# A mixture of experts whose biases move from TensorE to VectorE

**Profile.** One profiled execution on the slowest core, in us unless ns is written; L12 is line 12 of the kernel. 1 busy time (PEld: TensorE's weight loads), 2 busy tenths in 40 slices (PEclk: granted clock), 3 DMA queues, 4 the chain that ended last, 5 costly groups with the idle time before them and its releaser, 6 DMA issues. The chain is left out here.

```text
span 1660.0 us, 31227 instructions
## 1 busy us (share of the span) xinstructions
PE 1498.7 (90%) x10778; PEld 1336.0 (80%) x10778; DVE 963.3 (58%) x1700; ACT 673.2 (41%) x1389; POOL 744.4 (45%) x558
## 2 busy tenths in 40 slices
PE   5899999996999999997459999999995999999987
PEld 4799999996999889997448888888884788777776
DVE  5544444442888885435767776777774322276635
ACT  3355555554666663333123333333332311133354
POOL 3444445554777771101247666776773300022123
PEclk9899999997999999997569999999997799999978
DMA  6233334445544440002503444444335100031001
GB/s 216 71 129 117 118 128 141 140 163 208 189 153 153 153 170 22 2 2 86 199 17 50 124 124 121 119 84 93 51 50 140 44 1 0 4 75 37 2 8 45
DMA packets 98932, 155.49 MB, mean 94 GB/s; under 512 B 20657, under 2 KB 70466, under 8 KB 97758
## 3 DMA queue, kind: packets, MB, share of 16 engines
q1 hardware_dynamic: 85150, 134.58, 23.7%
q0 software_dynamic: 13632, 18.91, 7.1%
HBM read 112.28 MB, written 41.18 MB: 92 GB/s over the span
## 5 line engine op out<-in xcount | busy, mean ns | idle before, releaser
L1432 POOL DMA_INDIRECT m_sums<-x_y,m_ids x71 | 114.6, 1613 | 54.2 <-issue 19.2
L1427 POOL TENSOR_TENSOR x_af<-x_gu,x_sg 128x512 f32<-128x512 f32 x71 | 96.6, 1360 | 68.9 <-DVE x_gu L1506 59.9
L914 DVE TENSOR_TENSOR hl<-hf,hh 128x256 fp32r<-128x256 f32 x152 | 126.4, 832 | 0.2 <-ACT hh L883 0.2
L380 POOL TENSOR_TENSOR e_lo<-e_raw,e_hi 128x512 fp32r<-128x512 f32 x48 | 60.5, 1284 | 145.4 <-ACT e_hi L600 145.4
L948 DVE TENSOR_TENSOR hf<-bank,ge 128x256 f32<-128x256 f32 x152 | 63.9, 421 | 105.0 <-ACT ge L890 103.3
L1450 ACT ACTIVATE x_hi<-bank 128x256 fp32r<-128x256 f32 x71 | 27.3, 384 | 232.2 <-PE bank L1382 232.2
L890 ACT ACTIVATE ge<-bank 128x256 f32<-128x256 f32 x152 | 58.4, 384 | 151.5 <-PE bank L727 151.3
L358 POOL TENSOR_TENSOR qk<-rc,rs 128x512 f32<-128x512 f32 x64 | 81.1, 1278 | 69.8 <-DVE rs L665 68.6
L725 PE MATMUL bank<-ring,x_hi 128*128 x284 | 112.1, 395 | 0.0
L727 PE MATMUL bank<-ring,x_lo 128*128 x284 | 111.8, 394 | 0.0
L726 PE MATMUL bank<-ring,x_hi 128*128 x284 | 111.0, 391 | 0.0
(11 more groups left out here) (381 smaller groups left out, 4789.1 us busy)
## 6 DMA issues: line engine op xcount, KB each, us to landing
ring<-m_split SPq DMA_DIRECT2D x8, 3072.0 KB
m_split<-e_hi SPq DMA_DIRECT2D x48, 256.0 KB, 3.4
m_split<-e_lo SPq DMA_DIRECT2D x48, 256.0 KB, 3.8
w0s<-in_c_Wi SPq DMA_DIRECT2D x11, 1024.0 KB, 7.5
w1s<-in_c_Wi SPq DMA_DIRECT2D x11, 1024.0 KB, 7.5
w2s<-in_c_Wo SPq DMA_DIRECT2D x11, 1024.0 KB, 5.6
wsub<-in_c_wT SPq DMA_DIRECT2D x32, 256.0 KB, 3.3
e_raw<-in_m_guT SPq DMA_DIRECT2D x32, 256.0 KB, 4.4
```

Of the source, the lines that this page charges most:

```text
L380: pool.tensor_tensor(e_lo[n % 3][:, :], e_raw[n % 3][:, :], e_hi[n % 3][:, :].bitcast(F32), ALU.subtract).then_inc(e_los, 1)
L914: dve.tensor_tensor(hl[m % LAG][:, :], hf[m % 2][:, :], hh[m % LAG][:, :].bitcast(F32), ALU.subtract).then_inc(b_hl, 1)
L1427: pool.tensor_tensor(af[b % 2][:, :], gu[b % 2][:, :], sg[b % 2][:, :], ALU.mult).then_inc(x_a, 1)
L1432: pool.indirect_dma_start(scr[3], bass.IndirectOffsetOnAxis(ap=ids[:, b:b + 1], axis=0), y[b % 2][:, :], None, bounds_check=N + P - 1, com ...
```

**Timings so far.**

| | before |
|---|---|
| time, median of 3 runs | 1660.55 us (1658.51 to 1662.86) |
| time of the profiled execution | 1661.82 us |
| span of the profiled execution | 1660.0 us |
| granted TensorE clock, mean | 0.941 |
| PE busy | 1498.7 us, 90% |
| DVE busy | 963.3 us, 58% |
| POOL busy | 744.4 us, 45% |
| ACT busy | 673.2 us, 41% |

**Reference program.**

```python
logits = x @ router_weight.T + router_bias
topk_logits, topk_idx = jax.lax.top_k(logits, TOP_K)              # TOP_K = 4 of E = 8
topk_w = jax.nn.softmax(topk_logits)
combine = zeros((N, E)).at[arange(N)[:, None], topk_idx].set(topk_w)
gate_up = jnp.einsum('nd,ejd->nej', x, gate_up_proj) + gate_up_proj_bias    # 256 -> 2 * 512
gate, up = jnp.split(gate_up, 2, axis=-1)
gate = jnp.minimum(gate, 7.0)
up = jnp.clip(up, -7.0, 7.0)
act = (up + 1.0) * gate * jax.nn.sigmoid(1.702 * gate)
out = jnp.einsum('nei,edi->ned', act, down_proj) + down_proj_bias           # 512 -> 256
y = jnp.einsum('ned,ne->nd', out, combine)
# the caller: residual = residual + y
```

**Patch.** The gate and up biases are kept as rows on all 128 partitions for all eight experts (`rowb`), with 1 already added to the up bias, and VectorE adds them when it reads the products from PSUM; it reads the block's expert number into a register for that. The gate is no longer clipped ahead of its sigmoid: ScalarE computes gate * sigmoid(1.702 * gate) in one function, and its result is clipped at the value that it has at 7. VectorE also multiplies the two halves, which took a product on VectorE and one on GpSimd before. The down bias is left out of the blocks; for each token the sum of the down biases by its weights is one product of `db` and the transposed weights, added to the residual `xT` after the last block. The loads of ring slots 1 and 2 move from the end of `mix` to `route`, behind the loads of the bias rows, and a third buffer holds weighed output rows. In `mix` the splitting of the biases goes.

```diff
-def load_ring_bias(sp, scr, e, ringb, m_ring):
-
-    k = e % RING
-    sp.dma_start(ringb[0:2, k, 0:2 * IM].bitcast(F32), scr[1][:, e, :]).then_inc(m_ring[k], 16)
-    sp.dma_start(ringb[0:2, k, 2 * IM:].bitcast(F32), scr[4][:, e, :]).then_inc(m_ring[k], 16)
...
-                sp.wait_ge(g_bias_lo, 2)
-                for k, t in enumerate((bh, bl)):
-                    sp.dma_start(scr[1][k, :, :].rearrange("e (q p) -> (e q) p", p=P), t[:, :].bitcast(F32)).then_inc(g_bias_out, 16)
-                for k, t in enumerate((dbh, dbl)):
-                    sp.dma_start(scr[4][k, :, :], t[:, :].bitcast(F32)).then_inc(g_bias_out, 16)
+                sp.wait_ge(g_bias, 1)
+                sp.dma_start(scr[1].rearrange("e (q p) -> (e q) p", p=P), bt[:, :]).then_inc(g_bias_out, 16)
                 for u in range(U):
                     sp.wait_ge(g_row, u + 1)
                     sp.dma_start(scr[2][2 * u * P:2 * (u + 1) * P, 0:D].rearrange("(t p) d -> p t d", p=P),
                                  row[u % 4][:, :, :]).then_inc(g_out[u % 4], 16)
-                load_ring(sp, scr, 1, ring, m_ring)
-                load_ring(sp, scr, 2, ring, m_ring)
-                sp.wait_ge(g_bias_out, 64)
-                sp.wait_ge(g_bias_zero, 1)
-                for e in range(RING):
-                    load_ring_bias(sp, scr, e, ringb, m_ring)
+                sp.wait_ge(g_bias_out, 16)
...
+                dve.wait_ge(g_gub, 32)
+                ub = gub[:, :].rearrange("p (e q) -> p e q", e=EM)[:, :, JT:]
+                dve.tensor_scalar(ub, ub, 1.0, None, ALU.add).then_inc(g_bias_plus, 1)
...
             @block.sync
             def _(sp):
+                for e in range(EM):
+                    sp.dma_start(rowb[:, e, :], scr[1][e, :].partition_broadcast(P)).then_inc(b_in, 16)
+                load_ring(sp, scr, 1, ring, m_ring)
+                load_ring(sp, scr, 2, ring, m_ring)
                 sp.wait_ge(r_cb, 1)
                 sp.dma_start(scr[2][0:N, D:].rearrange("(t p) e -> p t e", p=P), cb[:, :, :]).then_inc(m_cb, 16)
...
                     mm.then_inc(r_tab, 1)
+                    if k == 0:
+                        pe.wait_ge(r_cb, 1)
+                        for t in range(PAIRS):
+                            mm = pe.transpose(banks[3 + t // 4][0:EM, (t % 4) * P:(t % 4 + 1) * P], cb[:, t, :], ident[:, :])
+                            if t % 4 == 3:
+                                mm.then_inc(r_wt_ready, 1)
...
+                for q in range(NTB):
+                    act.wait_ge(r_wt_ready, q + 1)
+                    act.activation(cbT[:, q * TB:(q + 1) * TB], banks[3 + q][0:EM, :], ACT.Copy).then_inc(r_wt, 1)
...
-                        load_ring_bias(sp, scr, e, ringb, m_ring)
-                    sp.wait_ge(m_ring[e % RING], 48 * (e // RING + 1))
+                    sp.wait_ge(m_ring[e % RING], 16 * (e // RING + 1))
...
                         bank = banks[2 * (b % 2) + r]
-                        pe.matmul(bank[:, :], one[:, :],
-                                  ringb[:, bass.ds(at, 1), r * IM:(r + 1) * IM].rearrange("p s n -> p (s n)"), start=True, stop=False)
                         for k in range(KT):
                             w = [ring[:, bass.ds(at, 1), part, (2 * k + r) * IM:(2 * k + r + 1) * IM].rearrange("p s n -> p (s n)")
                                  for part in range(2)]
-                            mm = mm3(pe, bank[:, :], [x[b % 2][:, k, :] for x in (xh, xl)], w, False, k == KT - 1)
+                            mm = mm3(pe, bank[:, :], [x[b % 2][:, k, :] for x in (xh, xl)], w, k == 0, k == KT - 1)
                     mm.then_inc(x_gu_ready, 1)
...
-                    pe.matmul(banks[6 + b % 2][:, 0:D], one[:, :],
-                              ringb[:, bass.ds(at, 1), 2 * IM:].rearrange("p s n -> p (s n)"), start=True, stop=False)
                     for j in range(JT):
                         w = [ring[:, bass.ds(at, 1), part, 2 * KT * IM + j * D:2 * KT * IM + (j + 1) * D].rearrange("p s n -> p (s n)")
                              for part in range(2)]
-                        mm = mm3(pe, banks[6 + b % 2][:, 0:D], [a[b % 2][:, j, :] for a in (ah, al)], w, False, j == JT - 1)
+                        mm = mm3(pe, banks[6 + b % 2][:, 0:D], [a[b % 2][:, j, :] for a in (ah, al)], w, j == 0, j == JT - 1)
                     mm.then_inc(x_down, 1)
...
+                for n in range(NTB * KT):
+                    t, o = n // KT, n % KT
+                    wait(pe, x_bias, n - 3)
+                    pe.matmul(banks[n % 4][:, :], db[:, o * P:(o + 1) * P], cbT[:, t * TB:(t + 1) * TB],
+                              start=True, stop=True).then_inc(x_bias_ready, 1)
...
-                def product(b):
-                    pool.wait_ge(x_t, b + 1)
-                    pool.wait_ge(x_sg, b + 1)
-                    wait(pool, x_ta_ready, b - 1)
-                    pool.tensor_tensor(af[b % 2][:, :], gu[b % 2][:, :], sg[b % 2][:, :], ALU.mult).then_inc(x_a, 1)
-
                 def add(b):
                     pool.wait_ge(x_y, b + 1)
                     wait(pool, x_z, 16 * b)
-                    pool.indirect_dma_start(scr[3], bass.IndirectOffsetOnAxis(ap=ids[:, b:b + 1], axis=0), y[b % 2][:, :], None,
+                    pool.indirect_dma_start(scr[3], bass.IndirectOffsetOnAxis(ap=ids[:, b:b + 1], axis=0), y[b % YB][:, :], None,
                                             bounds_check=N + P - 1, compute_op=ALU.add).then_inc(x_z, 16)
 
                 for b in range(3):
                     gather(b)
                 for i in range(NBK + 2):
-                    if on(i):
...
-                def sigmoid(b):
-                    act.wait_ge(x_gu, b + 1)
+                def gelu(b):
+                    act.wait_ge(x_ga, b + 1)
                     wait(act, x_a, b - 1)
-                    act.activation(sg[b % 2][:, :], ga[b % 2][:, :], ACT.Sigmoid, scale=SWIGLU_ALPHA).then_inc(x_sg, 1)
+                    act.activation(gl[b % 2][:, :], ga[b % 2][:, :], ACT.Gelu_apprx_sigmoid).then_inc(x_gl, 1)
 
                 def weighed(b):
                     act.wait_ge(x_down, b + 1)
                     act.wait_ge(x_wt, b + 1)
-                    wait(act, x_z, 16 * (b - 1))
-                    act.activation(y[b % 2][:, :], banks[6 + b % 2][:, 0:D], ACT.Copy, scale=wt[b % 2][:, :]).then_inc(x_y, 1)
+                    wait(act, x_z, 16 * (b - YB + 1))
+                    act.activation(y[b % YB][:, :], banks[6 + b % 2][:, 0:D], ACT.Copy, scale=wt[b % 2][:, :]).then_inc(x_y, 1)
 
                 for i in range(-1, NBK + 2):
...
-                def gate_clip(b):
+                def bias_of(b):
+                    return dve.value_load(after[0:1, b:b + 1], min_val=1, max_val=EM) - 1
+
+                def gate_biased(b, e):
                     dve.wait_ge(x_gu_ready, b + 1)
-                    wait(dve, x_t, b - 1)
-                    wait(dve, x_sg, b - 1)
-                    dve.tensor_scalar(ga[b % 2][:, :], banks[2 * (b % 2)][:, :], LIMIT, None, ALU.min)
-
-                def up_clip(b):
-                    dve.tensor_scalar(up[b % 2][:, :], banks[2 * (b % 2) + 1][:, :], 1.0, 1.0 - LIMIT, ALU.add, ALU.max).then_inc(x_gu, 1)
+                    wait(dve, x_gl, b - 1)
+                    dve.tensor_tensor(ga[b % 2][:, :], banks[2 * (b % 2)][:, :],
+                                      rowb[:, bass.ds(e, 1), 0:IM].rearrange("p e n -> p (e n)"), ALU.add).then_inc(x_ga, 1)
+
+                def up_biased(b, e):
+                    wait(dve, x_uc, b)
+                    dve.tensor_tensor(up[:, :], banks[2 * (b % 2) + 1][:, :],
+                                      rowb[:, bass.ds(e, 1), IM:].rearrange("p e n -> p (e n)"), ALU.add).then_inc(x_up, 1)
+
+                def up_clipped(b):
+                    dve.wait_ge(x_up, b + 1)
+                    wait(dve, x_a, b - 1)
+                    dve.tensor_scalar(uc[b % 2][:, :], up[:, :], 1.0 - LIMIT, 1.0 + LIMIT, ALU.max,
+                                      ALU.min).then_inc(x_uc, 1)
 
                 def rows_lo(b):
                     dve.wait_ge(x_xh, b + 1)
...
                     dve.tensor_reduce(wt[b % 2][:, :], wp[b % 2][:, :], AX.X, ALU.add).then_inc(x_wt, 1)
 
                 def gated(b):
-                    dve.wait_ge(x_gu, b + 1)
-                    wait(dve, x_a, b - 1)
-                    dve.scalar_tensor_tensor(gu[b % 2][:, :], up[b % 2][:, :], 1.0 + LIMIT, ga[b % 2][:, :],
-                                             ALU.min, ALU.mult).then_inc(x_t, 1)
+                    dve.wait_ge(x_uc, b + 1)
+                    dve.wait_ge(x_gl, b + 1)
+                    wait(dve, x_ta_ready, b - 1)
+                    dve.scalar_tensor_tensor(af[b % 2][:, :], gl[b % 2][:, :], top, uc[b % 2][:, :],
+                                             ALU.min, ALU.mult).then_inc(x_a, 1)
 
                 def act_lo(b):
                     dve.wait_ge(x_ah, b + 1)
```

(89 more changed lines are left out.)

**Forecast.** The prediction took TensorE to bound the expert stage: 1660.5 - 43 (bias matmuls) + 11 (given back by two close chains) + 5 (outside the loop) = 1633.5 us. It predicted 1633 us, range 1618 to 1652 us.

**After the run.** New time over old: 0.9921, so faster.

| | before | after |
|---|---|---|
| time, median | 1660.97 us (5 runs, 1658.51 to 1662.86) | 1650.33 us (5 runs, 1643.85 to 1653.13) |
| ratio after / before | | 0.9921 (95% interval 0.9906 to 0.9935) |
| span of the profiled execution | 1660.0 us | 1651.3 us |
| granted TensorE clock, mean | 0.941 | 0.944 |
| gate step to next gate step on VectorE, median of 70 | 5.41 us | 5.40 us |

The medians differ by 10.6 us, 0.6%; the ratio estimated over all the runs puts the gain at 0.8%, between 0.65 and 0.94%. The last line of the table is worked out from the start times of `x_ga` (the gate with its bias, or the clipped gate before the change) on VectorE: three matmuls left each block, and the block is as long as before. The page of the changed kernel shows the lighter engines: DVE lost 35 us and POOL 89 us of busy time.

The account below looks back on a forecast made before the run.

Parts of the forecast that it names:

- TensorE bounds the stage, and what leaves its queue comes back almost whole: Expert stage, 71 blocks: TensorE, busy 94.90 of 100 us, sets the pace, so removing its bias matmuls saves nearly their full time.
- The matmuls are worth 0.6 us a block, 43 us: Three bias matmuls per block, two in gate-up at 0.24 us and a narrower down one at half: 43 us over 71 blocks.
- The rows' lower half stands behind two PSUM reads, just when TensorE wants it; with the scatter-adds this gives back 0.15 us a block, 11 us: On VectorE, the next block's lower rows wait for two PSUM reads, not one; with the scatter-add chain, 11 us lost.
- The register load can show: VectorE's added register load in each block may cost visible time, as VectorE stays barely under the new 5.0 us period; unsized.
- The weight pick falls from 1 us to 0.2 us: VectorE's picking of the weight, 986 ns in the median, shortens to some 0.2 us without GpSimd's product, paying for the added clip.
- The way to a slower kernel: GpSimd's indirect DMAs keep the pick at 1 us: GpSimd's indirect DMAs hold up VectorE's SBUF-only work; VectorE needs about 5.8 us per block, kernel some 1672 us; slower: 0.06.
- The scatter-adds as a second chain: Scatter-adds, starting 4.50 us apart with nothing else to do, form a chain close to TensorE's; part of the 0.15 us per block.
- 2 us for the bias rows and 3 us for the bias products: Outside the loop: bias rows and two weight loads queue ahead of the routing-weight store, 2 us; eight final bias products, 3 us.

**Why the time fell by 10.6 us and not by 27 us.**

**The main cause.** What the three bias matmuls had cost TensorE came back as a wait of TensorE for its own sequencer, because VectorE now handed over the next block's rows 0.6 us later in its turn. The block stayed at 5.40 us (5.41 us before). What bounds it now is a closed ring of waits: VectorE finishes the lower half of the rows (`x_lo`), TensorE's sequencer waits for it, issues six matmuls, reads two registers (1.3 us) and issues the second half of the gate-up product, and VectorE waits for that product, adds the gate bias, adds the up bias and makes the next lower half. The proof is one exchange in VectorE's order: with the lower half of the rows made before the up bias is added, and all else of the change kept, the block took 4.88 us and the kernel 1634.47 us, which is 27.6 us under the 1662.03 us of the kernel before on the same chip. A further register read between the two halves of the product lengthened the changed kernel's block by its full 0.65 us and that of the kernel before by only 0.42 us, as a ring without slack and one with 0.24 us of slack should.

Point by point:

- *TensorE bounds the stage, and what leaves its queue comes back almost whole.* Right for the kernel before: with the three bias matmuls alone left out the block fell from 5.41 to 4.86 us and the kernel took 1632.07 us. It did not hold for what the change made. A second limit, the ring, lay about 0.24 us below TensorE's 5.41 us, and the change lengthened it by one VectorE read of PSUM (0.6 us) while it shortened it by one matmul (0.23 us) and its issue (0.12 us). That makes about 5.4 us, which is what the block took.
- *The matmuls are worth 0.6 us a block, 43 us.* The block lost 0.55 us when they alone were taken out, 38 us over 70 steps; the kernel lost 30 us of it. The sum has no term for what took the rest: the blocks at reloads of the weights got longer by 9 us in sum. The mean of 5.62 us from which it starts holds such blocks too; the median is 5.41 us.
- *The rows' lower half stands behind two PSUM reads, just when TensorE wants it; with the scatter-adds this gives back 0.15 us a block, 11 us.* This is the step that failed. The place was right and the size was wrong by more than three times: 0.52 us a block (5.40 against 4.88 us with the order exchanged). The forecast works its 0.15 us out from no rows and has nothing for what TensorE's sequencer does behind that wait. The array itself did not run dry there: its first gate-up matmul still followed the last down matmul at 0.12 us. But the sequencer waits for `x_lo` as well, and behind it has six matmuls to issue and 1.3 us of register reads before the second half can start, so it needed `x_lo` some 0.5 us before the array did. The page of the kernel before shows none of this, for those reads are not counted as busy.
- *The register load can show.* It was VectorE's that was meant; that one ends 2.2 us in the median, and never under 1.6 us, ahead of the gate addition that needs it, which VectorE starts when PE lets it (it sat idle for 95.3 us in sum there). The loads that showed were TensorE's, which the change had not touched.
- *The weight pick falls from 1 us to 0.2 us.* Right: 168 ns, never above 169 ns. The Trainium skill, "SBUF — State Buffer", section "Who interferes with whom", has a VectorE instruction with two inputs in SBUF contend with a GpSimd instruction that reads SBUF. This trace agrees, with a pick that took 986 ns beside GpSimd's product and 168 ns without it.
- *The way to a slower kernel: GpSimd's indirect DMAs keep the pick at 1 us.* It did not come: GpSimd still issues a gather and a scatter-add for each block, and no pick took over 169 ns.
- *The scatter-adds as a second chain.* They did not bound the changed kernel's block, since the exchange in VectorE's order shortened it and left them alone. They show at the block of 4.88 us, as 5 us more at the end.
- *2 us for the bias rows and 3 us for the bias products.* Too much: from the start of the trace to the first gate step the changed kernel was faster by 1.9 us (856.3 against 858.2 us), and from the last gate step to the end it took 407.4 us against 408.6 us. The bias products nearly reached the end of the stage: eight at 1.7 us, the last added to the residual from 1264.3 us on, while the next stage's first work on the sums began at 1265.3 us.

The time came out just inside the range, at its upper end, and that the kernel would be faster was right. Neither bears the reasoning out: the saving that was forecast, in the block, is 0.7 us of the 8.7 us by which the two profiled executions differ. The rest came from parts for which the forecast had no gain.

Where the gain comes from, in the two profiled executions (1660.0 and 1651.3 us): 1.9 us ahead of the first gate step, 5.6 us between the first and the last (393.2 and 387.6 us), 1.2 us behind it. The 5.6 us are not the block's median, which is worth 0.7 us, but fewer and shorter long blocks at the reloads of the weights (what the blocks add beyond the median falls from 14.5 to 9.6 us). Why those got fewer, and what gave the 1.9 and the 1.2 us, was not tried, and the changed kernel's own runs, from 1643.85 to 1653.13 us, are spread as widely as that.

**What to carry to other kernels.**

When work leaves the bounding engine, look for the next limit as a ring of waits: follow one turn from a wait of that engine's sequencer through everything it issues and reads, to the partner engine and back, and add it up from the rows. If the sum is within what you hope to save, the partner's order inside the turn matters more than its busy time: give first what the other side's sequencer waits for, then what only the next step needs. And slack read from a trace belongs to that block length; a move that fits into it at 5.4 us may not fit at 4.9 us.

**What the runs showed of the hardware.**

- A read of one register from SBUF holds up TensorE's sequencer by 0.64 us with its checks (297 ns load, 151 ns arithmetic, 18 ns check, and the time between); a third one, whose value nothing used, made the changed kernel's block 0.65 us longer. The engine's rows show it only as a short idle time named "issue" (0.26 us at 952.25), and the long modelled ends of the matmuls hide most of the hole: 0.66 us from start to start where 0.23 us are usual.
- A reload of a ring slot (3 MB) goes with late gathers and scatter-adds. In the kernel before, gathers landed in 2.9 us and scatter-adds in 3.9 us in the median, and beside the five reloads in 8.0 to 9.4 and 8.5 to 9.3 us. In the changed kernel one reload was issued at 1059.95 us and took 11.9 us to land; GpSimd's next scatter-add could go only when the one before it had landed, and a later turn's rows came late (timelines of GpSimd and TensorE):

```profile
1059.22 1.59 POOL L1422 DMA_INDIRECT m_sums<-x_y,m_ids  x1 [1.83 <-DMA m_sums<-x_y,m_ids]
1061.12 1.36 POOL L1416 DMA_INDIRECT x_rows<-m_rows,m_ids  x1 [0.30 <-issue]
1072.97 1.59 POOL L1422 DMA_INDIRECT m_sums<-x_y,m_ids  x1 [10.50 <-DMA m_sums<-x_y,m_ids]
```

```profile
1072.43 0.69 PE L1375 MATMUL bank<-ident,x_rows 128*128 128x128 f32 x2 [3.84 <-DMA x_rows<-m_rows,m_ids]
```

A faster block has less time to cover this: what the long blocks add grew from 9.1 to 19.5 us when the block went from 5.40 to 4.88 us, and took back a good quarter of that gain. With the block at 6.05 us all 70 steps together lie 0.5 us beyond their median, and TensorE never waited for gathered rows.
